# Last experts layer: expert coefficients spread to all partitions by DMA instead of by matmuls

**Trace summary.** One profiled execution on the slowest core, in us unless ns is written; L12 is line 12 of the kernel. 1 busy time (PEld: TensorE's weight loads), 2 busy tenths in 40 slices (PEclk: granted clock), 3 DMA queues, 4 the chain that ended last, 5 costly groups with the idle time before them and its releaser, 6 DMA issues. The chain is left out here.

```text
span 934.5 us, 17593 instructions
## 1 busy us (share of the span) xinstructions
PE 744.7 (80%) x5888; PEld 534.3 (57%) x5888; DVE 695.0 (74%) x1918; ACT 500.8 (54%) x971; POOL 428.4 (46%) x455
## 2 busy tenths in 40 slices
PE   3586888987854688889567888786699999999993
PEld 1265666766643577667434455454466666666671
DVE  5565887787745988888478999987677788778862
ACT  4243555554434334343416666665477767777771
POOL 7433565555544623222333455544364455445542
PEclk9588999999975889988779999987799999999996
DMA  5414332223050000000000000000000000000003
GB/s 143 91 32 89 72 68 54 53 53 63 5 131 0 1 1 1 0 0 1 0 1 0 1 1 0 1 1 1 1 1 0 1 1 1 0 0 0 1 1 90
DMA packets 31641, 22.48 MB, mean 24 GB/s; under 512 B 6302, under 2 KB 30540, under 8 KB 31564
## 3 DMA queue, kind: packets, MB, share of 16 engines
q1 hardware_dynamic: 31564, 21.50, 10.7%
HBM read 6.41 MB, written 2.10 MB: 9 GB/s over the span
## 5 line engine op out<-in xcount | busy, mean ns | idle before, releaser
L1283 POOL TENSOR_TENSOR re_weighed_low<-re_weighed,re_weighed_high 128x512 fp32r<-128x512 f32 x64 | 86.4, 1350 | 110.1 <-ACT re_weighed_high L1343 108.3
L265 POOL TENSOR_SCALAR_AFFINE_SELECT at_probs<-at_probs 128x512 f32<-128x512 f32 x128 | 81.0, 635 | 105.2 <-ACT at_probs L360 104.1
L580 DVE TENSOR_REDUCE at_neg_max<-bank 128x4 f32<-128x512 f32 x128 | 86.2, 686 | 57.8 <-PE bank L451 56.8
L360 ACT ACTIVATE at_probs<-bank 128x512 f32<-128x512 f32 x128 | 75.8, 595 | 93.7 <-PE bank L477 93.5
L1476 DVE TENSOR_TENSOR re_weighed<-re_hidden,bank 128x512 f32<-128x512 f32 x120 | 81.4, 683 | 57.1 <-ACT re_hidden L1331 43.8
L1331 ACT ACTIVATE re_hidden<-bank,b 128x512 f32<-128x512 f32 x128 | 87.7, 685 | 32.5 <-PE bank L858 29.9
L1343 ACT ACTIVATE re_weighed_high<-re_weighed 128x512 fp32r<-128x512 f32 x120 | 75.3, 628 | 28.5 <-DVE re_weighed L1476 27.3
L1414 PE MATMUL bank<-re_weighed_high,re_high_w 128*128 128x512 f32 x128 | 72.7, 568 | 2.8 <-DVE re_weighed_low L1283 2.3
L856 PE MATMUL bank<-rer_x_high,high_w 128*128 128x512 f32 x128 | 55.9, 437 | 8.5 <-PEq L1717 8.5
L446 PE MATMUL bank<-at_mask,ident_bf 128*128 128x512 bf16 x128 | 52.3, 409 | 11.4 <-DVE at_neg_max L580 7.7
L477 PE MATMUL bank<-at_q_rows,at_k_rows 128*128 128x128 bf16 x512 | 49.6, 221 | 8.0 <-DMA at_q_rows<-at_max_partsT 7.1
(11 more groups left out here) (317 smaller groups left out, 2057.1 us busy)
## 6 DMA issues: line engine op xcount, KB each, us to landing
at_q_rows<-at_q SPq DMA_DIRECT2D x48, 128.0 KB
at_k_rows<-at_k SPq DMA_DIRECT2D x48, 128.0 KB
out<-x_tokens SPq DMA_DIRECT2D x1, 2048.0 KB, 8.7
w<-in_L_ffn_eW SPq DMA_DIRECT2D x2, 960.0 KB
at_q_rows<-at_max_partsT SPq DMA_DIRECT2D x48, 8.0 KB, 2.3
x_tokens<-in_L_attn_x SPq DMA_DIRECT2D x1, 256.0 KB, 2.6
gate<-in_L_ffn_experts_gate SPq DMA_DIRECT2D x1, 256.0 KB, 9.7
up<-in_L_ffn_experts_up SPq DMA_DIRECT2D x1, 256.0 KB, 11.2
```

The costliest lines, as they stand in the source:

```text
L265: pool.affine_select(out=slot, in_=slot, compare_op=ALU.is_ge, fill=0.0, base=0, pattern=[[0, GROUP], [1, P]], channel_multiplier=-1)\
L360: act.activation(probs[:, n % PROBS, :], key_bank[u % 2][:, :], ACT.Exp, scale=SCALE)\
L580: dve.tensor_reduce(neg_max[:, t, g * GROUP:(g + 1) * GROUP], score_bank[u % 2][:, :].rearrange("p (j k) -> p j k", k=P), AX.X, ALU.max, n ...
L1283: engine.tensor_tensor(weighed_low[:, s, :], source[:, i % HIDDEN, :], weighed_high[:, s, :].bitcast(FP32), ALU.subtract).then_inc(done, 1)
```

**Starting point.**

| what | value |
|---|---|
| time, median of 3 runs | 935.94 us (934.67 to 937.14) |
| profiled execution, its own time | 936.26 us |
| span of the profile | 934.5 us |
| mean granted TensorE clock | 0.905 of full speed |
| TensorE matmul busy | 744.7 us (80%) |
| VectorE busy | 695.0 us (74%) |
| ScalarE busy | 500.8 us (54%) |
| GpSimd busy | 428.4 us (46%) |
| DMA moved | 22.48 MB, mean 24 GB/s |

**Reference program.**

```python
# xt: (tokens, 128); E = 15 experts, H = 128, K = 3
shared = relu(xt @ sW1 + sb1) @ sW2 + sb2
probs = softmax(xt @ router_W + router_b)
top_p, top_i = top_k(probs, K)
cw = zeros((n, E)).at[arange(n)[:, None], top_i].set(top_p)
h = relu(einsum('nd,edh->neh', xt, eW1) + eb1)
ye = einsum('neh,ehd->ned', h, eW2) + eb2
routed = einsum('ned,ne->nd', ye, cw)
return shared + routed
```

**Modification.** Each expert's coefficients stay in fp32, in one row of SBUF. One DMA per expert reads that row 128 times and writes it to all 128 partitions of an SBUF slot; five experts make a group, four groups of slots are used in turn. VectorE multiplies by the slot instead of by the PSUM bank. The coefficient matmuls, the selectors and the split into bf16 parts are gone, and the bias of the second product is one fp32 matmul instead of three bf16 ones. The router's steps for the next sequence stand earlier in every engine's program. The hardware loops of the layer are unrolled. A semaphore of the attention layer is merged into another, and the tiles of the RWKV layer's front are freed before the last layer.

```diff
+class RouterToAll(Router):
+    def coefs_as(self, sb):
+        self.coefT = [sb(f"coefT{i}", [P, TOK], FP32) for i in range(2)]
+    def coef_signals(self, sem):
+        pass
+    def split_coefs(self, dve, b):
+        T = 2 * TILES + 2
+        dve.wait_ge(self.top_done, T * b + 2 * TILES + 1)
+        dve.tensor_tensor(self.coef[:, :, :], self.probs[:, :, 0:self.E], self.left[:, :, 0:self.E], ALU.subtract)\
+           .then_inc(self.top_done, 1)
+    def move_parts(self, pe, b):
+        pe.wait_ge(self.top_done, (2 * TILES + 2) * (b + 1))
+        for t in range(TILES):
+            mm = pe.transpose(self.bank[0:self.E, t * P:(t + 1) * P], self.coef[:, t, :], self.ident[:, :])
+        mm.then_inc(self.coef_moved, 1)
+    def move_coef(self, act, b, p):
+        act.wait_ge(self.coef_moved, b + 1)
+        act.activation(self.coefT[p][0:self.E, :], self.bank[0:self.E, :], ACT.Copy).then_inc(self.coefT_done, 1)
...
+    GROUP = 5
+    SLOTS = 4
...
+    def spread(self, sp, n):
+        b, g = n // (self.E // self.GROUP), n % (self.E // self.GROUP)
+        if g == 0:
+            sp.wait_ge(self.r.coefT_done, b + 1)
+        for j in range(self.GROUP):
+            e = g * self.GROUP + j
+            row = self.r.coefT[b % 2][e:e + 1, :].rearrange("e (a k) -> e a k", a=1)
+            sp.dma_start(self.coef_slots[n % self.SLOTS][:, j, :], row.to_broadcast([1, P, TOK]))\
+              .then_inc(self.slot_loaded[n % self.SLOTS], 16)
...
+            @block.sync
+            def _(sp):
+                def spread(n):
+                    if n >= SLOTS:
+                        before = n - SLOTS
+                        sp.wait_ge(weighed_done, before // GROUPS * E + (before % GROUPS + 1) * GROUP)
+                    front.spread(sp, n)
+
+                for n in range(1, SEQS * GROUPS):
+                    spread(n)
+
...
                 def body(b, p, first=False, last=False, next_last=False):
                     for i in range(1, STEPS, 2):
                         take_low(pool, b, i, first, low_odd_done)
-                        if not first and i == 5:
+                        if not last and i == 3:
+                            r.split_x(pool, b + 1, 1 - p)
+                        if not last and not next_last and i == 5:
+                            r.norm.take_power(pool, b + 2)
+                        if not first and i == 7:
                             norm_out.take_power(pool, b - 1)
-                        if not last and i == 7:
-                            r.split_x(pool, b + 1, 1 - p)
-                        if not first and i == 9:
+                        if not first and i == 11:
                             add(b - 1)
-                        if not last and not next_last and i == 13:
-                            r.norm.take_power(pool, b + 2)
 
                 low_bits(pool, w2, high_2, low_2, high_bits_done, low_bits_done, before=1)
-                body(0, 0, first=True)
-                with pool.Fori(0, (SEQS - 4) // 2) as pair:
-                    b = 2 * pair + 1
-                    body(b, 1)
-                    body(b + 1, 0)
-                body(SEQS - 3, 1)
-                body(SEQS - 2, 0, next_last=True)
-                body(SEQS - 1, 1, last=True)
+                for b in range(SEQS):
+                    body(b, b % 2, first=b == 0, last=b == SEQS - 1, next_last=b == SEQS - 2)
...
                             copy_sum(b - 1, 1 - p)
                         if not last:
-                            if i < TILES:
-                                r.normalize(act, b + 1, tiles=(i,))
-                            if i == 6:
+                            if i == 1:
                                 r.move_xT(act, b + 1, 1 - p)
+                            if i == 4:
+                                r.exponents(act, b + 1)
                             if i == 9:
-                                r.exponents(act, b + 1)
-                            if i == 15:
                                 r.move_coef(act, b + 1, 1 - p)
+                        if b + 2 < SEQS and i >= STEPS - TILES:
+                            r.normalize(act, b + 2, tiles=(i - STEPS + TILES,))
...
-                def spread(b, p, i, first):
-                    m = b * E + i - 1
-                    if i == 1:
-                        pe.wait_ge(r.coefT_done, b + 1)
-                    if not first or i > 2:
-
-                        pe.wait_ge(weighed_done, m - 1)
-                    pe.matmul(coef_bank[(p + i) % 2][:, :], selectors[:, (i - 1) * P:i * P], r.coefT[p][:, :],
-                              start=True, stop=True).then_inc(coef_spread, 1)
-
                 def biases(b, p, first, second):
                     if not first and not second:
 
                         pe.wait_ge(sum_copied, b - 1)
-                    for i in range(3):
-                        pe.matmul(sum_bank[p][:, :], b2_parts[:, i, :], r.coefT[p][:, :], start=(i == 0), stop=False,
-                                  skip_group_check=True)
+                    pe.wait_ge(r.coefT_done, b + 1)
+                    pe.matmul(sum_bank[p][:, :], w["b2_rows"][:, :], r.coefT[p][:, :], start=True, stop=False,
+                              skip_group_check=True)
...
-                        if i >= 1:
-                            spread(b, p, i, first)
...
-                            if i == 5:
+                            if i == 0:
                                 r.move_x(pe, b + 1)
-                            if i == 7:
+                            if i == 2:
                                 r.take_logits(pe, b + 1)
-                            if i == 15:
+                            if i == 9:
                                 r.move_parts(pe, b + 1)
...
                 def weigh(b, p, i, first):
-                    n, m = b * STEPS + i, b * E + i - 1
+                    n, slot = b * STEPS + i, (b * GROUPS + (i - 1) // GROUP) % SLOTS
                     dve.wait_ge(hidden_done, n + 1)
-                    dve.wait_ge(coef_spread, m + 1)
+                    if (i - 1) % GROUP == 0:
+                        dve.wait_ge(front.slot_loaded[slot], 16 * GROUP * ((b * GROUPS + (i - 1) // GROUP) // SLOTS + 1))
 
                     if not first or i > HIDDEN:
                         dve.wait_ge((low_even_done, low_odd_done)[i % 2], b * (STEPS // 2) + (i - HIDDEN) // 2 + 1)
                     dve.tensor_tensor(weighed[:, i % HIDDEN, :], hidden[:, i % HIDDEN, :],
-                                      coef_bank[(p + i) % 2][:, :], ALU.mult).then_inc(weighed_done, 1)
+                                      coef_slots[slot][:, (i - 1) % GROUP, :], ALU.mult).then_inc(weighed_done, 1)
...
-                        if not first and i == 6:
+                        if not last and not next_last and i == 1:
+                            r.take_moments(dve, b + 2)
+                        if not last and i == 2:
+                            r.shift(dve, b + 1)
+                        if not last and i == 4:
+                            r.divide(dve, b + 1)
+                        if not last and i == 5:
+                            r.take_top(dve, b + 1)
+                        if not last and i == 6:
+                            r.split_coefs(dve, b + 1)
+                        if not first and i == 8:
                             out_moments(b - 1)
-                        if not first and i == 9:
+                        if not first and i == 11:
                             out_apply(b - 1, second)
-                        if not last and i == 8:
-                            r.shift(dve, b + 1)
-                        if not last and i == 10:
-                            r.divide(dve, b + 1)
-                        if not last and i == 11:
-                            r.take_top(dve, b + 1)
-                        if not last and i == 12:
-                            r.split_coefs(dve, b + 1)
-                        if not last and not next_last and i == 13:
-                            r.take_moments(dve, b + 2)
...
+            @block.sync
+            def _(sp):
+                front.spread(sp, 0)
...
                 r.move_coef(act, 0, 0)
                 apply_3(SEQS - 1)
+                r.normalize(act, 1)
```

More of the change, by code:

```diff
@@ L158, in attention_layer @@
         rows_filled = [sem(f"rows_filled{i}") for i in range(AHEAD)]
-        mask_filled = sem("mask_filled")
         v_zeroed = sem("v_zeroed")
@@ L287, in _ @@
                 fill_q(pool, 0)
-                pool.memset(mask[:, :], 0.0).then_inc(mask_filled, 1)
-                pool.wait_ge(mask_filled, 1)
+                pool.memset(mask[:, :], 0.0).then_inc(constants, 1)
+                pool.wait_ge(constants, constants_count + 1)
                 pool.affine_select(out=mask[:, :], in_=mask[:, :], compare_op=ALU.is_ge, fill=MASKED,
-                                   base=0, pattern=[[-1, P]], channel_multiplier=1).then_inc(mask_filled, 1)
```

(84 more changed lines are left out.)

**After the run.**

| what | before | after |
|---|---|---|
| time, median | 935.91 us (4 runs) | 1,689.51 us (4 runs, 1,686.86 to 1,690.22) |
| profiled execution, its own time | 936.26 us | 1,689.37 us |
| span of the profile | 934.5 us | 1,687.6 us |
| mean granted TensorE clock | 0.905 | 0.727 |
| TensorE matmul busy | 744.7 us (80%) | 766.9 us (45%) |

The account below looks back on a forecast made before the run. Transfers out of one SBUF partition were to bound the kernel, with TensorE mostly waiting: 668 us to the first coefficients, 120 x 9.7 = 1,164 us, and 21 us to the end gave about 1,850 us, range 905 to 2,000.

Parts of the forecast that it names:

- the old pace of the layer: Last experts layer: to keep it, each transfer had to land in about 1.9 us, or 135 GB/s out of one partition.
- geometric middle: Coefficient transfers: estimated rate of one partition as source, between 6.4 and 102 GB/s: 26 GB/s, or 10 us per transfer.
- The sum: Whole kernel: 668 us to first coefficients, 1,164 us of transfers, 21 us to the end, about 1,850 us.
- this middle term: Last experts layer: 120 transfers at 9.7 us each, 1,164 us, with TensorE mostly waiting.
- The way to the other side: Last experts layer: repeated reads of one row run near the store's rate, 1.1 us each; about 915 us; a good fifth.
- second case: Last experts layer: quick repeated reads, 28 us off, some given back, about 915 us; chance a good fifth.
- 28 us of matmuls: Last experts layer, TensorE's path: removing 120 coefficient matmuls at 0.23 us each saves at most 28 us.
- the give-back: VectorE's multiply in the last layer: gives some of the 28 us back, both operands in SBUF beside GpSimd; no separate size.

**Why the prediction was right, and what in it was off.**

**What sets the time.** The prediction said that one partition is too slow a source for 256 KB transfers, so that they and not TensorE set the pace. That is what happened, and it is the main cause: 120 transfers took 1,006 us, 8.4 us each, or 31 GB/s, where the old pace of the layer wanted one about every 2.0 us (235 us over 120 steps, which the prediction rounded to 1.9). The same transfers with a source over all 128 partitions gave 929.03 us in place of 1,689.51.

**Why it is slow.** The prediction had only the drop from 247 GB/s for a store out of all 128 partitions to 102 GB/s for transfers that write 16. It divided the 102 by 16, took 6.4 and 102 GB/s as bounds for one partition as a source, and 26 GB/s as their geometric middle. Those transfers read all 128 partitions and write to 16 that stand eight apart, so their rate gives no bound for one partition as a source; the low one was out by four times. The middle was near by luck: the rate stood at 27 GB/s between short rises. The unit is not the single partition but a block of four: with each transfer split over four partitions of one block they ran at 29 GB/s (1,787 us), over four blocks at 82 GB/s (1,073 us). The Trainium skill, "SBUF — State Buffer", Door 1 on the DMA port swizzle, states that partitions 0 to 3 (with 32 to 35) share one port and 4 to 7 (with 36 to 39) another, and gives about 27.2 GB/s per port. The trace agrees for one block: 27 GB/s steadily, and up to 58 for a few us where experts pass from one block to the next. Four blocks gave less than four times that, 82 GB/s. The half of that rule on 32 to 39 was not tried.

**The sum.** It put 668 us before the transfers, 1,164 us for them and 21 us behind them, 1,850 us with rounding; measured were 653, 1,006 and 28 us. The 1,164 us are 120 times 9.7 us, a figure for which the prediction names no row: its own estimate was 10 us, with which the sum would have been 1,889 us, also inside its range of 905 to 2,000. Most of the miss of 160 us is this middle term: a transfer at 9.7 us in place of 8.4. At a steady 27 GB/s 9.7 us is what 256 KB take; but one queue holds several transfers at once, and where the experts pass from one block of four to the next, two blocks are read together. The start came 14 us sooner, most of it because the layers ahead ran quicker in this profile (below), which the prediction did not have at all. The end was 7 us longer, as all of the last five experts were still to be done when their group landed.

**The way to the other side.** The prediction's second case was that if repeated reads were quick, 28 us of matmuls would come off, VectorE would give some back, and the time would be about 915 us. With quick transfers the kernel took 929.03 us (source over all partitions of SBUF) and 925.88 us (one row in HBM), where the kernel before took 934.44 us beside them. The mechanism was right and the give-back undersized: inside the layer it took all of the 28 us. In the layer's 120 multiplies, the first to the last start took 235 us before (679.3 to 914.5) and 234 us with the source over all partitions (668.6 to 903.0). With both operands in SBUF a multiply takes 1.01 us in the mean in place of 0.68, 40 us in all, as it waits for GpSimd; with the coefficient operand in a static PSUM bank and no transfers the kernel took 900.64 us and the same stretch 212 us, against 925.35 us and 234 us with that operand in SBUF and no transfers. The Trainium skill, "SBUF — State Buffer", Who interferes with whom, states that a VectorE instruction with two SBUF inputs contends with a GpSimd instruction that reads SBUF, and that the later one waits to the end of the first. The trace agrees: without transfers 48 of the 120 multiplies took over 0.75 us, and each of them started while a GpSimd operation ran and ended 0.55 us behind it.

**What the small gain is.** With the source over all partitions the median is 5.4 us below that of the kernel before (934.44 us in the same batch). The profiled executions lie 11 us apart (934.5 and 923.7 us), nearly all of it ahead of the last layer. About half of that seems to be no effect of the change: the kernel before alone ranged from 929.05 to 938.07 us over 17 runs, with a granted clock of 0.917 in the quickest and 0.905 in the slowest, and the two profiles stand at 0.905 and 0.917. The rest fits one thing that the change took out, the filling of the selectors on GpSimd during the second layer. It held GpSimd for 7.8 us (312.3 to 320.1 us):

```profile
L892 POOL TENSOR_SCALAR_AFFINE_SELECT re_selectors<-re_selectors x3: 1890/1890/1895, 314.1 to 318.2; 128x1920 bf16<-128x1920 bf16 x3
L887 POOL MEMSET re_selectors<- x1: 1697/1697/1697, 312.3 to 312.3; 128x1920 bf16 x1
```

Right behind it the second layer's first output is added, in the kernel before and with the source over all partitions:

```profile
335.11 1.28 POOL L948 TENSOR_TENSOR x_tokens<-x_tokens,sw_yn 128x512 f32 x1 [1.72 <-ACT sw_yn L100]
```

```profile
329.09 1.29 POOL L979 TENSOR_TENSOR x_tokens<-x_tokens,sw_yn 128x512 f32 x1 [1.73 <-ACT sw_yn L100]
```

That is 6.0 us; by the end of the second layer's coefficients (437.1 against 426.9 us) it has grown to 10 us, with a clock of 0.84 against 0.91 from 400 to 420 us. No run changed the fill alone, so neither share is shown.

**What to carry to other kernels.**

A copy of one SBUF row to all partitions by DMA is priced by its source: all bytes pass the path of one block of four partitions, here 27 GB/s (partitions 0 to 15 were tried), although the DMA engines show as 88% busy. Before moving an operand out of PSUM, look at what the engine's second input and GpSimd would then share: here that alone cost 25 us (925.35 against 900.64 us), close to the 28 us that the matmuls were to save. A high DMA share with low GB/s (0.88 at 32 GB/s) was here the sign of a narrow source.

**What the runs showed of the hardware.**

- One row in HBM read 128 times per transfer kept pace with the layer (129 GB/s, 925.88 us), while one row in SBUF gave 27 GB/s between short rises, 31 in the mean.
- Four partitions of one block: 29 GB/s; four partitions in four blocks: 82 GB/s, not four times 27. The missing quarter is unexplained.
- Four 64 KB transfers were slower than one of 256 KB out of the same block (1,787 against 1,690 us), at 29 against 32 GB/s. The smaller ones landed in 9.9 us against 27.6, and the rate rose less where the block changes (41 against 58 GB/s); the cause was not tried.
- A VectorE multiply with two SBUF operands took 0.69 us in the median and 1.01 us in the mean beside GpSimd, and 0.68 us in the mean, never over 0.69, with one operand in PSUM. GpSimd was busy for 106 and 111 of the same 190 us. The slow ones, 48 of 120, all started while a GpSimd operation ran.
